# Experts' results stored by slot and read back per chunk by index into the second layer

**Profiler page.** The page is one execution under the profiler, slowest core; times in us unless marked ns, Lnnn a source line. Parts: engine busy times, 40 slices in busy tenths (PEclk is TensorE's granted clock), DMA queues, the critical chain, the costliest instruction groups (busy, mean ns, idle before and its releaser), DMA issues. The chain is left out here.

```text
span 717.2 us, 13618 instructions
## 1 busy us (share of the span) xinstructions
PE 540.8 (75%) x4820; PEld 251.7 (35%) x4820; DVE 484.7 (68%) x944; ACT 439.6 (61%) x802; POOL 259.9 (36%) x420
## 2 busy tenths in 40 slices
PE   3664889899988989988898998888775176136774
PEld 1441233333332333333333333311764154124564
DVE  4999779799788987898977888900474213226544
ACT  1970378678877877877887787775064122008862
POOL 2561012222221243222372122161055717458552
PEclk9995599999999999999999999996655578558996
DMA  7389436457405413213420130100331061012022
GB/s 173 100 172 275 94 97 162 118 183 205 84 7 112 99 40 64 52 32 66 81 54 6 51 75 23 35 10 5 96 96 57 30 240 34 18 56 74 16 45 59
DMA packets 65747, 59.08 MB, mean 82 GB/s; under 512 B 12281, under 2 KB 56046, under 8 KB 65668
## 3 DMA queue, kind: packets, MB, share of 16 engines
q1 hardware_dynamic: 56992, 51.92, 29.5%
q10 hardware_dynamic: 6128, 2.90, 1.5%
q0 software_dynamic: 2560, 3.39, 1.5%
HBM read 30.97 MB, written 29.88 MB: 85 GB/s over the span
## 5 line engine op out<-in xcount | busy, mean ns | idle before, releaser
L901 DVE TENSOR_REDUCE neg_max<-bank 128x2 f32<-128x1024 f32 (+2 forms) x320 | 342.0, 1114 | 60.9 <-PE bank L814 56.8
L932 ACT ACTIVATE probs<-ring 128x512 f32<-128x512 f32 (+4 forms) x485 | 301.9, 677 | 76.8 <-PE ring L842 65.1
L842 PE MATMUL ring<-q_operand,k_operand 56*128 56x512 bf16 (+3 forms) x768 | 165.0, 337 | 18.3 <-ACT probs L932 14.7
L863 PE MATMUL sums<-probs,v_all 128*9 128x512 f32 (+3 forms) x1536 | 166.0, 505 | 4.9 <-POOL probs L969 3.3
L969 POOL TENSOR_SCALAR_AFFINE_SELECT probs<-probs 128x512 f32<-128x512 f32 x128 | 80.6, 635 | 217.2 <-ACT probs L932 216.4
L814 PE MATMUL bank<-k_operand,q_operand 54*128 54x512 bf16 (+3 forms) x768 | 142.6, 340 | 7.0 <-DVE v_all L598 5.3
L842 PEld LDWEIGHTS ring<-q_operand,k_operand 56*128 56x128 bf16 x768 | 50.4, 94 | 151.3 <-ACT probs L932 104.9
L808 PE MATMUL bank<-masks 64*128 64x128 bf16 (+2 forms) x768 | 71.0, 224 | 7.1 <-DVE neg_max L901 5.7
L814 PEld LDWEIGHTS bank<-k_operand,q_operand 54*128 54x128 bf16 x768 | 45.8, 97 | 23.9 <-DVE neg_max L901 12.1
L808 PEld LDWEIGHTS bank<-masks 64*128 64x128 bf16 x768 | 36.0, 96 | 42.5 <-DVE neg_max L901 30.5
L863 PEld LDWEIGHTS sums<-probs,v_all 128*9 128x9 f32 x1536 | 23.4, 88 | 55.9 <-issue 44.3
(11 more groups left out here) (173 smaller groups left out, 670.4 us busy)
## 6 DMA issues: line engine op xcount, KB each, us to landing
q_operand<-q_rows SPq DMA_DIRECT2D x64, 96.0 KB, 3.8
k_operand<-k_rows SPq DMA_DIRECT2D x32, 192.0 KB, 4.6
q_rows<-early SPq DMA_DIRECT2D x36, 128.0 KB, 2.4
k_rows<-early SPq DMA_DIRECT2D x36, 128.0 KB, 2.4
expert_rows<-fill SPq DMA_DIRECT2D x16, 258.0 KB, 3.3
rows<-expert_rows SPq DMA_DIRECT2D x8, 516.0 KB, 7.5
weighted_sums<-osum SPq DMA_DIRECT2D x128, 18.0 KB
sums_in<-in_L_attn_x SPq DMA_DIRECT2D x4, 512.0 KB, 8.0
```

What stands on the lines that cost most here:

```text
L842: last = nc.tensor.matmul(psS[:, bank, w * j:w * j + w], k_op[rows, buf, p, P * kb:P * kb + P], q_op[rows, buf, c, p, q0:q0 + w], start=Tr ...
L863: last = nc.tensor.matmul(psO[32 * i:32 * i + HD + 1, q0:q0 + w], v_all[:, n, kb, i, :], probs[:, u % NPROBS, i // 2, i % 2, 0:w], start=u ...
L901: nc.vector.tensor_reduce(neg_max[:, n % 2, slot, kc, :, pairs[0]:pairs[-1] + 1, t % CH], src, AX.X, ALU.max, negate=True).then_inc(a_read, 1)
L932: nc.scalar.activation(dst, src, ACT.Exp).then_inc(ring_read, 1)
```

**Old kernel.**

- time, median of 3 runs: 710.97 us (707.25 to 714.12)
- profiled execution: 718.98 us, span 717.2 us
- busy over the span: PE, DVE, ACT, POOL: 540.8, 484.7, 439.6, 259.9 us
- expert rows: last scatter begins: 575.55 us
- first matmul of the expert stage: 583.04 us
- last scatter of results begins: 636.53 us
- VectorE starts the first chunk of the last stage: 642.11 us
- granted TensorE clock, 577.6 to 596.5 / 596.5 to 629 / 629 to 642 us: 0.84 / 0.62 / 0.50
- granted TensorE clock, 642 to 669 / 669 to 691 / 691 to 717.2 us: 0.82 / 1.00 / 0.73

**Task.**

```python
def _L0_ffn_ref(inputs, Wr, br, W1, b1, W2, b2):
    ...
    probs = jax.nn.softmax(x @ Wr + br, axis=-1)
    gate = jnp.max(probs, axis=-1, keepdims=True)
    idx = jnp.argmax(probs, axis=-1)
    mask = jax.nn.one_hot(idx, E, dtype=jnp.float32)
    pos = (jnp.cumsum(mask, axis=0) * mask).astype(jnp.int32)
    mask = mask * (pos < C).astype(jnp.float32)
    ...
    expert_in = jnp.einsum('nd,nec->ecd', x, dispatch)
    h = jax.nn.relu(jnp.einsum('ecd,edf->ecf', expert_in, W1) + b1[:, None, :])
    eo = jnp.einsum('ecf,efd->ecd', h, W2) + b2[:, None, :]
    out = jnp.einsum('ecd,nec->nd', eo, combine)

def _L1_attn_ref(x, Wq, Wk):       # x: 4 x 1024 x 128, softmax over axis 0 of x
    q, k = x @ Wq.T, x @ Wk.T
    scores = jnp.einsum('sbd,tbd->bst', q, k) / scale
    align = jax.nn.softmax(jnp.tanh(scores), axis=2)
    return jnp.einsum('bst,tbd->sbd', align, x)

def _L1_ffn_ref(x, weight, disha):
    return x @ weight.T + pooled @ disha   # pooled: the two halves of x added

x = x + _L0_attn_ref(_layernorm(x), ...)
x = x + _L0_ffn_ref(_layernorm(x), ...)
x = x + _L1_attn_ref(_layernorm(x), ...)
x = x + _L1_ffn_ref(_layernorm(x), ...)
```

**Patch.** Results of the experts are written by slot, with 8 ordinary stores on SyncE, into a new table. The residual rows are loaded into the layout of the second layer before the expert stage. TensorE turns the slots into that layout too, in 16 small matmuls. In the last stage GpSimd fetches the results of a chunk by four indirect DMAs. The result tile `ye` already holds residual plus gated result, and a fetch overwrites the residual in `x2`; rows whose slot lies outside of the table leave it as it is. The inverse root is still `pow` on GpSimd; the Newton step behind it is four instructions on VectorE in place of five on GpSimd, with the negation of the mean folded in. The order of the last stage comes from the list scheduler that the routing stage used, with the fetches as steps of it; that scheduler now counts the hop from one step to the next in the length of a way, in the routing stage as well. The matmuls without use ahead of the last stage are gone, and the column of token numbers too.

```diff
-XG, X1, TOK, GATE, ROW = 0, D, 2 * D, 2 * D + 1, 2 * D + 2
+XG, X1, GATE, ROW = 0, D, 2 * D, 2 * D + 1
...
+def list_schedule(items, hop, soon):
+
+
+    for i, (_, _, _, after) in items.items():
+        after += [(i[0], i[1] - 1)] if (i[0], i[1] - 1) in items else []
+    followers = {i: [] for i in items}
+    for i, (_, _, _, after) in items.items():
+        for a in after:
+            followers[a].append(i)
+    rank = {}
+
+    def height(i):
+        if i not in rank:
+            rank[i] = items[i][1] + max([height(f) + hop for f in followers[i]], default=0)
+        return rank[i]
+
+    free = dict(dve=0.0, act=0.0, pe=0.0, pool=0.0)
+    done, order = {}, []
+    while len(order) < len(items):
+        ways = []
+        for i, (engine, time, at, after) in items.items():
+            if i not in done and all(a in done for a in after):
+                start = max([free[engine], at] + [done[a] + (hop if items[a][0] != engine else 0) for a in after])
+                ways.append((start, i))
+        first = min(ways)[0]
+        start, i = max((w for w in ways if w[0] <= first + soon), key=lambda w: height(w[1]))
+        free[items[i][0]] = done[i] = start + items[i][1]
+        order.append(i)
+    return order
...
     for _, _, _, after in items.values():
         after[:] = [a for a in after if a in items]
-    followers = {i: [] for i in items}
-    for i, (_, _, _, after) in items.items():
-        after += [(i[0], j) for j in [i[1] - 1] if (i[0], j) in items]
-        for a in after:
-            followers[a].append(i)
-    rank = {}
-
-    def height(i):
-        if i not in rank:
-            rank[i] = items[i][1] + max([height(f) for f in followers[i]], default=0)
-        return rank[i]
-
-    HOP, SOON = 120, 300
-    free = dict(dve=0.0, act=0.0, pe=0.0, pool=0.0)
-    done, order = {}, []
-    while len(order) < len(items):
-        ways = []
-        for i, (engine, time, at, after) in items.items():
-            if i not in done and all(a in done for a in after):
-                start = max([free[engine], at] + [done[a] + (HOP if items[a][0] != engine else 0) for a in after])
-                ways.append((start, i))
-        first = min(ways)[0]
-        start, i = max((w for w in ways if w[0] <= first + SOON), key=lambda w: height(w[1]))
-        free[items[i][0]] = done[i] = start + items[i][1]
-        order.append(i)
-    return order
+    return list_schedule(items, 120, 300)
...
 def last_plan():
 
-    STAGES = [("m0", "dve", 2500, None), ("p0", "pool", 2300, None), ("a0", "act", 1800, ("mixed", 4)), ("t3", "pe", 1200, ("x3", 1)),
-              ("x3", "act", 650, ("s", 2)), ("u", "pe", 950, ("ut", 1)), ("ut", "act", 650, ("s", 2)), ("s", "pe", 1200, ("te", 1)),
-              ("te", "act", 1350, ("mixed", 2)), ("mask", "pool", 1350, None), ("mixed", "pe", 1300, ("mix", 1)),
-              ("mix", "dve", 4300, None), ("p1", "pool", 2300, None), ("a1", "act", 1800, ("t4", 2)), ("t4", "pe", 1200, ("x4", 1)),
-              ("x4", "act", 650, ("f", 2)), ("f", "pe", 1200, ("add", 1)), ("add", "dve", 750, None)]
-    HOP = 120
-    free = dict(dve=0.0, act=0.0, pe=0.0, pool=0.0)
-    at, done, order = [0] * CHUNKS, {}, []
-    while any(a < len(STAGES) for a in at):
-        ways = []
-        for j, a in enumerate(at):
-            if a == len(STAGES):
-                continue
-            name, engine, time, held = STAGES[a]
-            ready = done[STAGES[a - 1][0], j] + HOP if a else 0.0
+    XE, DEEP = 4, 2
+    STAGES = [("g", "pool", 5200, None), ("m0", "dve", 1450, None), ("p0", "pool", 1050, None), ("n0", "dve", 750, None), ("a0", "act", 1700, ("mixed", XE)), ("t3", "pe", 900, ("x3", 1)),
+              ("x3", "act", 620, ("s", DEEP)), ("u", "pe", 1100, ("ut", 1)), ("ut", "act", 620, ("s", DEEP)), ("s", "pe", 1100, ("te", 1)),
+              ("te", "act", 1260, ("mixed", DEEP)), ("mask", "pool", 1300, None), ("mixed", "pe", 1100, ("mix", 1)),
+              ("mix", "dve", 3000, None), ("p1", "pool", 1050, None), ("n1", "dve", 750, None), ("a1", "act", 1700, ("t4", DEEP)), ("t4", "pe", 900, ("x4", 1)),
+              ("x4", "act", 620, ("f", DEEP)), ("f", "pe", 1100, ("add", 1)), ("add", "dve", 700, None)]
+    items = {}
+    for j in range(CHUNKS):
+        for at, (name, engine, time, held) in enumerate(STAGES):
+            items[name, j] = (engine, time, 0, [(STAGES[at - 1][0], j)] * (at > 0))
             if held and j >= held[1]:
-                if (held[0], j - held[1]) not in done:
-                    continue
-                ready = max(ready, done[held[0], j - held[1]] + HOP)
-            if a < at[j - 1] or j == 0:
-                ways.append((max(ready, free[engine]), -a, j))
-        start, _, j = min(ways)
-        name, engine, time, _ = STAGES[at[j]]
-        free[engine] = done[name, j] = start + time
-        order.append((name, j))
-        at[j] += 1
-    return order
+                items[name, j][3].append((held[0], j - held[1]))
+    return list_schedule(items, 150, 150)
...
         for k in range(CHUNKS):
             sp.wait_ge(x1_ready, k + 1)
-            sp.dma_start(x2_dram[CW * k:CW * k + CW, :].rearrange("(u p) d -> p u d", p=P),
+            sp.dma_start(x1_dram[CW * k:CW * k + CW, :].rearrange("(u p) d -> p u d", p=P),
                          rows[:, CH * k:CH * k + CH, X1:X1 + D]).then_inc(x1_out, 16)
+        sp.wait_ge(x1_out, 16 * CHUNKS)
+        for j in range(CHUNKS):
+            if j < CHUNKS - 1:
+                sp.wait_ge(row_ready, CH * (j + 1))
+            else:
+                sp.wait_ge(row_by_dve, CH)
+            for q in range(B):
+                src = x1_dram[S * q:S * q + S, :].rearrange("(u t) d -> t u d", t=32)
+                sp.dma_start(x2[32 * q:32 * q + 32, CH * j:CH * j + CH, :], src[:, CH * j:CH * j + CH, :]).then_inc(x2_in[j], 16)
         sp.wait_ge(scattered, 16 * TILES)
-        sp.wait_ge(x1_out, 16 * CHUNKS)
         for e in range(E):
             sp.dma_start(es[:, e, :, :].rearrange("p a f -> p (a f)"),
                          slots_dram[CAP * e:CAP * e + CAP, :].rearrange("(p a) f -> p (a f)", a=CH)).then_inc(es_in[e], 16)
-        sp.wait_ge(x2_out, 16 * E * CH)
-        for j in range(CHUNKS):
-            for q in range(B):
-                src = x2_dram[S * q:S * q + S, :].rearrange("(u t) d -> t u d", t=32)
-                sp.dma_start(x2[32 * q:32 * q + 32, CH * j:CH * j + CH, :], src[:, CH * j:CH * j + CH, :]).then_inc(x2_in[j], 16)
+        for e in range(E):
+            sp.wait_ge(ye_ready, e + 1)
+            sp.dma_start(y_dram[CAP * e:CAP * e + CAP, :].rearrange("(p a) d -> p a d", a=CH), ye[:, e, :, :]).then_inc(y_out, 16)
         for j in range(CHUNKS):
...
-        def send_tokens(e, a):
-            pool.wait_ge(ye_ready, e + 1)
-            nc.gpsimd.indirect_dma_start(
-                out=x2_dram, out_offset=bass.IndirectOffsetOnAxis(ap=es[:, e, a, TOK:TOK + 1].bitcast(U32), axis=0),
-                in_=ye[:, e, a, :], in_offset=None, bounds_check=B * S - 1, oob_is_err=False).then_inc(x2_out, 16)
-
-        links = [0]
-
-        def link(ins):
-            links[0] += 1
-            ins.then_inc(p_chain, 1)
-            pool.wait_ge(p_chain, links[0])
-
-        def scales_of(z, j):
+        def fetch(j):
+
+            if j == 0:
+                pool.wait_ge(back_ready, 1)
+                pool.wait_ge(y_out, 16 * E)
+            pool.wait_ge(x2_in[j], 16 * B)
+            for u in range(CH * j, CH * j + CH):
+                nc.gpsimd.indirect_dma_start(
+                    out=x2[:, u, :], out_offset=None, in_=y_dram,
+                    in_offset=bass.IndirectOffsetOnAxis(ap=back[:, u:u + 1], axis=0),
+                    bounds_check=E * CAP - 1, oob_is_err=False).then_inc(y_in[j], 16)
+
+        def root(z, j):
             pool.wait_ge(ve_ready[z], j + 1)
             c = slice(CH * j, CH * j + CH)
-            v, r, t = ve[:, z, c], rs[:, z, c], nt[:, z, 0, c]
-            link(nc.gpsimd.tensor_tensor(r, v, half_pow[:, 0:CH], ALU.pow))
-            link(nc.gpsimd.tensor_tensor(t, r, r, ALU.mult))
-            link(nc.gpsimd.tensor_tensor(t, t, v, ALU.mult))
-            link(nc.gpsimd.tensor_scalar(t, t, -0.5, 1.5, ALU.mult, ALU.add))
-            link(nc.gpsimd.tensor_tensor(t, t, r, ALU.mult))
-            nc.gpsimd.tensor_tensor(nt[:, z, 1, c], mv[:, z, c, 0], t, ALU.mult).then_inc(nt_ready[z], 1)
+            nc.gpsimd.tensor_tensor(rs[:, z, c], ve[:, z, c], half_pow[:, 0:CH], ALU.pow).then_inc(root_ready[z], 1)
...
-        pool.wait_ge(x1_out, 16 * CHUNKS)
-        for e in range(E):
-            for a in range(CH):
-                send_tokens(e, a)
         for name, j in LAST_ORDER:
-            if name == "p0":
-                scales_of(0, j)
+            if name == "g":
+                fetch(j)
+            elif name == "p0":
+                root(0, j)
             elif name == "mask":
                 mask(j)
             elif name == "p1":
```

(76 more changed lines are left out.)

**Outcome.** The edit saved 1.4% of the run time.

The changed kernel takes 700.37 us (median of 4, 699.64 to 706.13) against 712.16 us before: a ratio of 0.9856, 95% interval 0.9818 to 0.9894. That is 12 us gained where 22 us were forecast; the time lies within the forecast's range of 680 to 703 us, the gain is half of what was said. The profiled execution took 700.41 us with a span of 698.6 us.

A forecast was written before the change was run, and what follows sets the result against it. It took the way from experts to last stage, with GpSimd's scatters, as the bound. From 605 us, 82 us of stage, 3 stalls, 2 store gave 692, plus 3 for clock and waits; gain near 22, so 689 us, range 680 to 703.

The forecast's parts named there:

- The experts run free of the unknown waits: Expert stage: VectorE's 24.7 us of remote waits come from GpSimd's scatters and go with them; results in their table by about 605 us.
- The first chunk 29 us earlier: Start of the last stage: after four fetches and a landing, the first chunk starts near 613 us instead of 642.1 us.
- The last fetch ends 50 us after the first begins: GpSimd in the last stage: about 67 us of work in all, long ways first, last fetch ending some 50 us after the first begins.
- The chain of one chunk behind the last fetch takes about 30 us: End of the last stage: after the last fetch only one chunk's chain remains, about 30 us.
- 8 us for stalls, store and clock: Additions to the last stage: some 3 us of stalls, 2 us for the store, 3 us for low clock and instruction waits.
- the stage of 82 us: Last stage: fetches and the last chunk's chain make 82 us from 605 us; the stage had lasted 75 us.
- The fetches as the source of the growth: Last stage, GpSimd: 5.1 us of fetches per chunk are added, so the stage becomes longer than 75 us.
- 3 us for the low clock: Start of the last stage: TensorE begins at the low clock; with instruction waits during the fetches this costs 3 us more.
- VectorE's added Newton steps lie under this: Last stage: the Newton steps added to VectorE are hidden under the other work and add no time.
- The order by longest remaining ways: Last stage: the plan puts the long ways first, so the last fetch ends some 50 us after the first begins.

**Why the prediction was right on the direction and too high on the gain.**

The main cause of the measured gain of 12 us is that two parts of the change work together: the results are fetched per chunk instead of scattered and loaded back, and the Newton step behind each inverse root moves from GpSimd to VectorE. Either alone gained nothing. The main cause of the miss is the end of the last stage: 47.9 us passed behind the last fetch, where the forecast had left at most 40. Kernels timed beside the one before gave these ratios:

| | Newton step on GpSimd | Newton step on VectorE |
|---|---|---|
| results scattered, loaded back | 1 | 0.998 (0.9947 to 1.0014) |
| results fetched per chunk | 1.0003 (0.9973 to 1.0034) | 0.9848 (0.9805 to 0.9891), with the new order 0.9856 |

All are in the old rule of ordering (earliest start, then the chunk that is furthest on), except the 0.9856 of the change in full, which takes the longest remaining way first. Fetching starts the last stage 29 us earlier and puts 42 us of fetches (32 at 1.31 us with the gap) on GpSimd within it. With the Newton step there as well the stage grew by 31 us, from 75.1 to 106.3 us, and nothing was won. Moving the Newton step off GpSimd brought the stage to 92.2 us, and the kernel 12 us under the one before. The same move without fetches left the stage at 74.1 us: VectorE, busy for 26.8 of its first 30 us, took GpSimd's place in the chain of waits. That this is why it won nothing is read from that chain and not tested.

Point by point:

- **The experts run free of the unknown waits: right.** The forecast read VectorE's 24.7 us of waits for "remote" as caused by GpSimd's scatters of results. In the changed kernel the experts ran at 2.19 us each with no such wait. With the scatters kept and only the Newton step moved, 24.4 us of them were there again, in three waits. That they go with the scatters is shown; how a scatter holds an engine is not. The forecast saw only VectorE's part: before the change ScalarE had 18.6 us of such waits in the same stretch.
- **The first chunk 29 us earlier: right.** Measured 64.4 to 35.1 us, that is 29.3 us. About 25 us of it are the experts (the last result was ready 50.8 us after the first load of expert rows before, 25.8 us after), the rest the shorter way behind them.
- **The last fetch ends 50 us after the first begins: right.** It was 51.4 us (599.26 to 650.7 us).
- **The chain of one chunk behind the last fetch takes about 30 us: wrong, and this is the step that failed.** The forecast took the last chunk as if the others had kept up. It added 2 us in making 82 of 50 and 30, and 8 us for stalls, store and clock, so at most 40 us behind the last fetch; measured were 47.9 us, 650.7 to 698.6 us. These rows of the changed kernel show the last fetch and the first ScalarE step of a second half:
```profile
649.73 1.00 POOL L1340 DMA_INDIRECT early<-expert_out,back  x1 [0.30 <-issue]
...
663.16 1.65 ACT L1739 ACTIVATE xn<-early,nt 128x128 f32<-128x128 f32 x4
```
  When the last fetch ended, two of the eight chunks were through their first half and none had begun its second. Then VectorE was nearly full, 16.83 of 19 us, by the window:
```profile
651.00:670.00 19.00, 14.44 (x84) 11.36 (x84) 16.83 (x88) 15.34 (x35) 11.71 (x12) 0.91 0.01 3
```
  Counted from the first load of the expert rows, the forecast puts the end at 117.3 us (27.3 to the first fetch and 90 behind it) and it came at 128.0 us. Of these 10.7 us, 7.9 lie behind the last fetch, 1.4 in the fetches and 1.4 ahead of them. That the stage of 82 us was forecast from the first chunk as well as from the first fetch is a coincidence of its sum.
- **The backlog is not the new order's alone.** With the old rule put back and all else kept, some second halves were finished early, but the last fetch came later: 59.9 us from the first fetch to the end of the last, and 38.7 us behind it, the same sum within 0.7 us. What exactly sets that sum stays open. Without the fetches the stage in the new order still took 85.4 us, more than the forecast's 82, and in the old rule 73.6 us. So in the changed kernel two limits lie close together, the fetches on GpSimd and the order with its low clock: taking away the fetches alone won 7.5 us of the stage, the order alone 0.7 us, both 19.3 us.
- **The fetches as the source of the growth: right in kind, too small in size.** With the fetches left out under the old rule the stage was 73.6 us, with them 92.2 us: 18.6 us, and 7.5 us more ahead of it. In the new order leaving them out shortened the stage by only 7.5 us, from 92.9 to 85.4. The forecast had let the stage grow by 7 us; it grew by 17.8.
- **3 us for the low clock: not confirmed.** Nine matmuls without use put back raised the clock of the first 10 us of TensorE's work from 0.50 to 0.96 and the time stayed at 701.21 us, ratio 0.9861 (0.9817 to 0.9905); the interval leaves room for the 3 us. The clock does cost something where GpSimd isn't the limit: without fetches, in the new order, the stage was 85.4 us with a clock of 0.53 over 40 us and 79.3 us at 1.00.
- **"VectorE's added Newton steps lie under this": right for the time, wrong in weight.** They cost nothing that could be measured with the fetches in, but the forecast gave the whole gain to the scatters and the reload, and named the move only as five small instructions less on GpSimd. With the Newton step put back on GpSimd, in the old order, the kernel measured 1.0003: without this move there is no gain.
- **The order by longest remaining ways: taken as harmless.** The forecast said only that the plan puts the long ways first. With fetches it made no difference (0.9848 against 0.9856). Without them it cost 11.8 us. It puts fetches for two later chunks ahead of the first power, and it leaves all second halves for the end.
- **What was luck.** The direction and the earlier start were reasoned and came out as said. That the time still fell within 680 to 703 us is owed to the width of the range: the forecast gain was nearly twice the measured one.

**What to carry to other kernels.**

Before work is moved so that a stage starts earlier, sum up what the stage then has on its fullest engine, with the gaps between instructions: here 69 us on GpSimd, with the last fetch ending 51 us after the first and 48 us more behind it, in a stage that had taken 75 us in all. Of an earlier start of 29 us, 18 were given back. Where one part of a change loads an engine and another unloads it, time all four combinations: each part alone measured nothing beyond its interval here, and together they gave 1.5%. And the time behind the last transfer is the chain of one item only if the others have kept up; count what they still owe by then.

**What the runs showed of the hardware.**

- While GpSimd issued its indirect scatters, VectorE stood still for 24.7 us in three waits that the profile calls "remote", and ScalarE for 18.6 us, one of them 11.32 us long. In the changed kernel such a wait goes with the 32 scatters of expert rows too: the small copy of the turned slots waited 13.0 us, though TensorE had turned them by 559.6 us, and ran at 572.16 us, behind the last of these scatters. The 32 indirect fetches, at the same rate, left no such wait on VectorE in any of the four kernels that have them. The cause is open.
```profile
572.16 0.19 DVE L1437 CAST back<-ring 128x32 uint32<-128x32 f32 x1 [13.03 <-remote]
```
- Small VectorE instructions of 0.16 us took 1.24 us when they met GpSimd's mask multiplication; they ended with it. The timeline of the kernel after:
```profile
655.05 1.27 POOL L1352 TENSOR_TENSOR ee<-ee,samet 128x512 f32<-128x512 f32 x1 [2.02 <-ACT ee L1764]
655.10 1.24 DVE L1470 SCALAR_TENSOR_TENSOR nt<-nt,rs 128x4 f32<-128x4 f32 x1
```
  The Trainium skill, page "SBUF — State Buffer", section "Who interferes with whom", says that a VectorE instruction with two SBUF inputs contends with a GpSimd instruction that reads SBUF, that the port pair they share is an exclusive lock, and that the order of issue decides which of them is blocked. The trace agrees for this instruction and two more like it, with 1.24 us for 0.16 us. A fourth, at 643.31 us, has only one tensor as its input and took 1.27 us beside a mask all the same. The four cost some 4 us in all, so a Newton step on VectorE isn't wholly rid of GpSimd.
- An indirect DMA of 128 rows held GpSimd for 0.98 us where it scattered and 1.0 us where it fetched, with a gap of 0.30 us behind it in both cases. The Trainium skill, page "DMA: Bandwidth & Descriptors", section "SWDGE vs HWDGE vs iDMA", says that for DMAs issued from GpSimd a core of that engine computes the descriptors in software. This fits with the time being GpSimd's own, 42 us of it for 32 fetches.
- With the fetches left out and 16 matmuls without use ahead of the last stage, TensorE, busy and at 1.00 until 604.2 us, had a clock of 0.50 after 2.74 us of idle time, and stayed there from 612 to 620 us while it was busy 6.36 of 8 us.
